# Combination of layer 0: the first choice's row weighted on ScalarE instead of VectorE

## The chip, the core and the metric

The kernel runs on one core of a Trainium2 chip. The metric is the time of one execution on the device in microseconds (us), as the median of several runs. The engines are named as the profile names them: PE (TensorE), DVE (VectorE), ACT (ScalarE), POOL (GpSimd) and SP (SyncE, which only issues transfers here).

## What is computed

The reference is a network of two layers over 4 sequences of 1024 tokens with 256 features. Each layer modulates a normalised input, mixes along the sequence (linear attention in layer 0, a recurrence in layer 1), and then sends every token to its two best of 8 experts. The change lies at the end of layer 0's experts. Cut to that place:

```python
scores, indices = jax.lax.top_k(probs, TOP_K)              # two experts for each token
scores = scores / jnp.sum(scores, axis=-1, keepdims=True)
combined = jnp.einsum('tei,eih,te->th', g * u, down_w, w)  # each choice's result times its weight
...
x = x + gb * _L0_ffn_ref(h, ...)                           # gate of the token's sequence, then the residual
h = _layernorm(x, axis=-1) * (1 + ca) + sa                 # layer 1 starts from statistics of x
```

## The kernel before

The work is written engine by engine in blocks; between two blocks all engines meet. `gated_blocks` computes layer 0's experts and leaves their rows, sorted by expert, in the DRAM tensor `y0`. The next block is `combine` (L2424 and following): it brings each token's two rows back into the tokens' order and adds them to `x`. After it come `layer_stats` (mean and inverse deviation, and a load of layer 1's modulation by SP) and `recurrence`.

In `combine` the 4096 tokens are 32 tiles of 128 tokens by 256 features.

- POOL (L2445) issues two indirect DMAs for each tile, one for each choice, 64 in all. They go round four buffers (`NBUF`) of `y`, so from the fifth tile on POOL first waits for `y_used`, which tells that the tile four places earlier has been read.
- DVE works through the tiles in pairs. For both tiles of a pair it does each step before it goes on to the next step: `TENSOR_SCALAR` (first choice's row times its weight, into `s1`, L2455), `SCALAR_TENSOR_TENSOR` (second choice's row times its weight plus `s1`, L2458, which counts `y_used`), a product with the gate (L2462), the sum with `x` (L2465), and the statistics of `x` (`bn_stats`, L2468). Each step waits on semaphores for the one before. The first step of a tile waits until both of that tile's DMAs have landed.
- After the pairs that begin with tiles 4 and 12, DVE also computes tables for the recurrence (`coefficients`, L1159 and L1162: two `TENSOR_SCALAR` and two `SCALAR_TENSOR_TENSOR` on 128x1024).
- ACT and PE have nothing to do in this block. No scheduler is at work: the order on each engine is the order of the code.

The second step of a pair's second tile, the four products and sums, and the two statistics form one unbroken run on DVE, called the pair's burst below.

Of the kernel before, what the change touches and what calls it, by code (L numbers as in the profile page):

```python
# [16 lines left out]
ACT = mybir.ActivationFunctionType  # L17
ALU = mybir.AluOpType
# [5 lines left out]
NT = TOK // P  # L24
# [36 lines left out]
def counter(n=0):  # L61


    def more(k=1):
        nonlocal n
        n += k
        return n
    return more
# [66 lines left out]
def experts_of(nc, A, env, layer, out=None, then=False):  # L135
    with ExitStack() as st:
# [28 lines left out]
        if layer == 0:  # L165
            own["coef"] = sb("coef", [P, 2, KD, SEQ])
            combine(nc, A, own)
            if then:
                layer_stats(nc, own, 2, [])
                recurrence(nc, A, own)  # L170
        else:
            last_results(nc, own, out)
# [981 lines left out]
def coefficients(dve, env, scratch, k, step, n):  # L1154

    par, rot, coef = (env[q] for q in ("par", "rot", "coef"))
    init_re, init_im = par[:, 2, k:k + 1], par[:, 3, k:k + 1]
    for i, q in enumerate((init_im, init_re)):
        dve.tensor_scalar(scratch[:, i], rot[:, 1, k, 0:SEQ], q, None, ALU.mult).then_inc(step, 1)  # L1159
    dve.wait_ge(step, n(2))  # L1160
    for i, (q, sign) in enumerate(((init_re, ALU.add), (init_im, ALU.subtract))):
        dve.scalar_tensor_tensor(out=coef[:, i, k, :], in0=rot[:, 0, k, 0:SEQ], scalar=q, in1=scratch[:, i],  # L1162
                                 op0=ALU.mult, op1=sign).then_inc(step, 1)
    dve.wait_ge(step, n(2))
# [1259 lines left out]
def combine(nc, A, env):  # L2424

    with ExitStack() as st:
        sb = lambda n, s, dt=F32: st.enter_context(nc.sbuf_tensor("cb0_" + n, s, dt))
        sem = lambda n: st.enter_context(nc.semaphore("cb0_" + n))
        x, modb, weight, get = (env[k] for k in ("x", "modb", "weight", "get"))
        NBUF = 4  # L2430
        y = sb("y", [P, NBUF, 2, D])
        s1 = sb("s1", [P, NBUF, D])
        fetched = [sem(f"fetched{i}") for i in range(NBUF)]
        scratch = sb("scratch", [P, 2, SEQ])
        y_used, step, coef_step = sem("y_used"), sem("step"), sem("coef_step")
        n = counter()
        block = st.enter_context(nc.Block())

        @block.gpsimd
        def _(pool):  # L2440
            for t in range(NT):
                if t >= NBUF:
                    pool.wait_ge(y_used, t - NBUF + 1)
                for c in range(2):
                    pool.indirect_dma_start(y[:, t % NBUF, c, :], None, env["y0"].ap(),  # L2445
                                            bass.IndirectOffsetOnAxis(ap=get[:, c, t:t + 1], axis=0)
                                            ).then_inc(fetched[t % NBUF], 16)

        @block.vector
        def _(dve):  # L2450
            for t in range(0, NT, 2):
                pair = [(i, i % NBUF) for i in (t, t + 1)]
                for i, q in pair:
                    dve.wait_ge(fetched[q], 32 * (i // NBUF + 1))
                    dve.tensor_scalar(s1[:, q], y[:, q, 0], weight[:, 0, i:i + 1], None, ALU.mult).then_inc(step, 1)  # L2455
                for i, q in pair:
                    dve.wait_ge(step, 3 * t + i - t + 1)
                    dve.scalar_tensor_tensor(out=s1[:, q], in0=y[:, q, 1], scalar=weight[:, 1, i:i + 1], in1=s1[:, q],  # L2458
                                             op0=ALU.mult, op1=ALU.add).then_inc(y_used, 1)
                for i, q in pair:  # L2460
                    dve.wait_ge(y_used, i + 1)
                    dve.tensor_tensor(s1[:, q], s1[:, q], modb[:, i // TPB, GATE_B, :], ALU.mult).then_inc(step, 1)  # L2462
                for i, q in pair:
                    dve.wait_ge(step, 3 * t + i - t + 3)
                    dve.tensor_tensor(x[:, i], x[:, i], s1[:, q], ALU.add).then_inc(step, 1)  # L2465
                for i, q in pair:
                    dve.wait_ge(step, 3 * t + i - t + 5)
                    dve.bn_stats(env["stats"][:, i], x[:, i]).then_inc(env["stats_done"], 1)  # L2468
                if t in (4, 12):
                    coefficients(dve, env, scratch, t // 8, coef_step, n)  # L2470
# [66 lines left out]
```

## Time and profile before

| | us |
|---|---|
| median of 3 runs | 2168.33 (2168.32 to 2169.11) |
| the profiled execution's own time | 2164.97 |
| its span | 2163.2 |
| from POOL's first DMA issue of `combine` to the end of its last | 86.0 (1191.35 to 1277.36) |
| busy in that stretch: POOL, DVE, ACT, PE | 66.8, 59.3, 0, 0 |
| PE, DVE, ACT, POOL busy over the whole span | 1578.9, 1306.0, 831.9, 639.3 |

The span is what the profiler saw from the first to the last instruction; the execution's own time has 1.8 us around it. The profiled execution was 3.4 us faster than the median. Busy times are read stage by stage: PE has 73% of the whole span but nothing in `combine`. The table's line on the 86.0 us comes from the timeline; an engine's busy time in the stretch, from the view that sums by stretch.

### The profile page before, as it was taken

To read this page: it belongs to the slowest core of one execution; us is meant where nothing else is said; L and a number is where in the kernel's file an instruction comes from. 1 tells how busy PE (TensorE), PEld (TensorE's weight loads), DVE (VectorE), ACT (ScalarE), POOL (GpSimd) and SP (SyncE) were. 2 spreads that over 40 slices of the span, in tenths; PEclk is the share of its full clock that TensorE was granted. 3 is DMA by queue.
4 is the path that set the end of the run, shared out by engine and by line. 5 is a ranking of instruction groups with operands and counts; after the bars stand their busy time and mean duration, and the time that the engine had idled before them with its cause. 6 is when DMAs were issued, how large, how long until landed. Compare 5 with 4: busy or idle time off the path is not lost. (4 is left out here: it accounts for less than half of the span.)

```text
span 2163.2 us, 26653 instructions
## 1 busy us (share of the span) xinstructions
PE 1578.9 (73%) x8736; PEld 1245.2 (58%) x8736; DVE 1306.0 (60%) x2656; ACT 831.9 (38%) x1437; POOL 639.3 (30%) x426
## 2 busy tenths in 40 slices
PE   2989898964988279999999002253099999999970
PEld 0534343423877268888888001143089999899960
DVE  6366766774666657777775658888234343434455
ACT  0575757562433144545443003021045344435320
POOL 1302020001144624444442744406611011111146
PEclk7888898986999689999999555555589999999985
DMA  6700000000011534444442330012212221222125
GB/s 215 265 1 1 1 0 0 1 1 30 1 39 39 180 132 145 145 145 145 145 145 88 89 125 0 0 40 76 87 65 89 81 79 39 81 73 87 55 80 165
DMA packets 116362, 171.85 MB, mean 79 GB/s; under 512 B 9912, under 2 KB 84024, under 8 KB 116032
## 3 DMA queue, kind: packets, MB, share of 16 engines
q1 hardware_dynamic: 104000, 137.37, 19.2%
q0 software_dynamic: 12288, 33.57, 4.9%
q8 instruction: 37, 0.61, 0.1%
q14 instruction: 37, 0.30, 0.0%
HBM read 108.73 MB, written 62.18 MB: 79 GB/s over the span
## 5 line engine op out<-in xcount | busy, mean ns | idle before, releaser
L2272 PE MATMUL ex_gp<-ex_hT,w_part 128*128 128x432 f32 x1152 | 251.5, 374 | 26.9 <-DVE ex_aT L2376 25.1
L2272 PEld LDWEIGHTS ex_gp<-ex_hT,w_part 128*128 128x128 f32 x1152 | 223.9, 197 | 42.9 <-DVE ex_aT L2376 31.0
L2025 POOL TENSOR_TENSOR w_part<-staging,w_part 128x2048 fp32r<-128x2048 f32 (+1 forms) x44 | 163.2, 3727 | 242.7 <-ACT w_part L2088 242.7
L2301 PE MATMUL ex_yp<-ex_aT,w_part 128*128 128x432 f32 x1152 | 231.7, 360 | 0.0
L2301 PEld LDWEIGHTS ex_yp<-ex_aT,w_part 128*128 128x128 f32 x1152 | 214.7, 188 | 9.1
L2330 ACT ACTIVATE ex_gp<-ex_gp 128x432 f32<-128x432 f32 x192 | 99.7, 519 | 298.2 <-PE ex_gp L2272 298.2
L2376 DVE TENSOR_TENSOR ex_aT<-ex_gp,ex_aT 128x432 fp32r<-128x432 f32 x192 | 114.0, 606 | 137.0 <-ACT ex_aT L2334 137.0
L2238 POOL TENSOR_TENSOR w_part<-staging,w_part 128x2048 fp32r<-128x2048 f32 x14 | 63.7, 4572 | 377.1 <-ACT w_part L2326 377.1
L1436 POOL DMA_INDIRECT slots<-dn_hall,put x128 | 134.8, 1053 | 134.8 <-DVEq L1745 97.7
L2132 DVE TENSOR_TENSOR ex_aT<-ex_a,ex_aT 128x512 fp32r<-128x512 f32 x92 | 160.0, 1740 | 2.3
L2070 PE MATMUL ex_dd<-w_part,ex_aT 128*128 128x256 f32 x1104 | 143.5, 286 | 1.5
L2059 PE MATMUL ex_gp<-ex_hT,w_part 128*128 128x512 f32 x552 | 142.1, 393 | 2.1 <-DVE ex_hT L2121 2.1
L2059 PE MATMUL ex_up<-ex_hT,w_part 128*128 128x512 f32 x552 | 140.7, 390 | 0.0
L2070 PEld LDWEIGHTS ex_dd<-w_part,ex_aT 128*128 128x128 f32 x1104 | 135.0, 191 | 6.1 <-DVE ex_aT L2132 6.0
L2138 DVE TENSOR_TENSOR ex_a<-ex_up,ex_silu 128x512 f32<-128x512 f32 x92 | 63.6, 692 | 101.5 <-ACT ex_silu L2100 96.9
L2384 DVE COPY ex_yT<-ex_yp 128x432 f32<-128x432 f32 x48 | 29.2, 608 | 153.9 <-PE ex_yp L2301 153.9
L2100 ACT ACTIVATE ex_silu<-ex_gp 128x512 f32<-128x512 f32 x92 | 55.0, 598 | 164.6 <-PE ex_up L2059 164.6
L2059 PEld LDWEIGHTS ex_up<-ex_hT,w_part 128*128 128x128 f32 x552 | 104.1, 189 | 21.9
L2059 PEld LDWEIGHTS ex_gp<-ex_hT,w_part 128*128 128x128 f32 x552 | 102.9, 190 | 22.9 <-issue 2.5
L490 POOL TENSOR_TENSOR at_oT<-at_sums,at_den 128x512 f32<-128x512 f32 x16 | 20.9, 1308 | 300.6 <-DVE at_den L943 300.6
L1218 PE MATMUL rc_tp<-ident,rc_h 128*128 128x128 f32 x64 | 15.9, 422 | 125.5 <-ACT rc_h L1245 125.5
L953 DVE TENSOR_SCALAR at_frac<-at_u 128x512 f32<-128x512 f32 x128 | 81.8, 680 | 37.6 <-PE at_u L588 24.8
(307 smaller groups left out, 3142.3 us busy)
## 6 DMA issues: line engine op xcount, KB each, us to landing
slots<-zero SPq DMA_DIRECT2D x70, 256.0 KB, 3.1
staging<-L_ffn_w SPq DMA_DIRECT2D x16, 1024.0 KB, 8.5
staging<-L_ffn_gate_w SPq DMA_DIRECT2D x23, 512.0 KB, 4.8
staging<-L_ffn_up_w SPq DMA_DIRECT2D x23, 512.0 KB, 5.9
staging<-L_ffn_down_w SPq DMA_DIRECT2D x23, 512.0 KB, 6.9
ex_rows<-slots SPq DMA_DIRECT2D x23, 512.0 KB, 3.9
y<-ex_ysb SPq DMA_DIRECT2D x23, 512.0 KB, 3.0
ex_rows<-slots SPq DMA_DIRECT2D x24, 432.0 KB
```

The lines of the kernel that those rows point to most:

```text
L953: dve.tensor_scalar(frac[:, at + i], u[at + i][:, :], ROUND, ROUND, ALU.add, ALU.subtract).then_inc(turn_ready, 1)
L1436: pool.indirect_dma_start(slots, bass.IndirectOffsetOnAxis(ap=put[:, c, t:t + 1], axis=0), hall[:, t, :], None, bounds_check=slots.shape[0 ...
L2025: i = pool.tensor_tensor(w_part[par][:, 1, c], staging[par][:, c], w_part[par][:, 0, c].bitcast(F32), ALU.subtract)
L2059: mm = pe.matmul(to[f % 2][:, :], w[:, pw, c:c + P], hT[:, ph, k, :], start=k == 0 and q == 0, stop=k == KD - 1 and q == 2)
L2070: mm = pe.matmul(dd[t // 2][:, (t % 2) * D:(t % 2 + 1) * D], aT[:, pa, k, t * P:(t + 1) * P], w[:, pw, WIN + k * D:WIN + (k + 1) * D], sta ...
L2132: dve.tensor_tensor(aT[:, 1, f, :], a[:, f % 2], aT[:, 0, f, :].bitcast(F32), ALU.subtract).then_inc(a_done, 1)
L2138: dve.tensor_tensor(a[:, f % 2], upp[f % 2][:, :], silu[:, f % 2], ALU.mult).then_inc(a_ready, 1)
L2238: i = pool.tensor_tensor(w_part[par][:, 1, c], staging[:, c], w_part[par][:, 0, c].bitcast(F32), ALU.subtract)
L2272: mm = pe.matmul(gp[f % NA][:, 0:BLK], w_part[s // NB1 % 2][:, pw, c:c + P], hT[:, ph, k, :], start=k == 0 and q == 0, stop=k == KD - 1 an ...
L2301: mm = pe.matmul(yp[j][:, 0:BLK], w[:, pw, c:c + P], aT[:, pa, k, :], start=k == 0 and q == 0, stop=k == FK - 1 and q == 2)
L2330: act.activation(gp[f % NA][:, 0:BLK], gp[f % NA][:, 0:BLK], ACT.Silu).then_inc(a_ready, 1)
L2376: dve.tensor_tensor(aT[:, 1, f, :], gp[f % NA][:, 0:BLK], aT[:, 0, f, :].bitcast(F32), ALU.subtract).then_inc(a_done, 1)
```

## The change

DVE's first step goes to ACT, as an `activation` with function Copy whose scale is the column of weights. ACT gets a program in this block: for each tile it waits until the tile's DMAs have landed and, from the fifth tile on, until the pair that used the same `s1` buffer has been added to `x`; then it writes `s1` and counts a new semaphore `weighed`. DVE's second step now waits for `weighed` instead of its own first step. The counts of `step` change with that. POOL's program is the same.

```diff
+        @block.scalar
+        def _(act):
+            for t in range(NT):
+                q = t % NBUF
+                act.wait_ge(fetched[q], 32 * (t // NBUF + 1))
+                if t >= NBUF:
+                    act.wait_ge(step, 2 * (t - NBUF - (t - NBUF) % 2) + 4)
+                act.activation(s1[:, q], y[:, q, 0], ACT.Copy, scale=weight[:, 0, t:t + 1]).then_inc(weighed, 1)
+
...
                 for i, q in pair:
-                    dve.wait_ge(fetched[q], 32 * (i // NBUF + 1))
-                    dve.tensor_scalar(s1[:, q], y[:, q, 0], weight[:, 0, i:i + 1], None, ALU.mult).then_inc(step, 1)
-                for i, q in pair:
-                    dve.wait_ge(step, 3 * t + i - t + 1)
+                    dve.wait_ge(weighed, i + 1)
                     dve.scalar_tensor_tensor(out=s1[:, q], in0=y[:, q, 1], scalar=weight[:, 1, i:i + 1], in1=s1[:, q],
                                              op0=ALU.mult, op1=ALU.add).then_inc(y_used, 1)
```

On DVE, the pair ahead of the first tables and the pair behind them read as follows before the change (`cb_s` is `s1`, `cb_y` is `y`):

```order
L2455 TENSOR_SCALAR cb_s<-cb_y,weight 128x256 x2
L2458 SCALAR_TENSOR_TENSOR cb_s<-cb_y,weight,cb_s 128x256 x2
L2462 TENSOR_TENSOR cb_s<-cb_s,modb 128x256 x2
L2465 TENSOR_TENSOR x<-x,cb_s 128x256 x2
L2468 BN_STATS stats<-x 128x6 x2
L1159 TENSOR_SCALAR cb_scratch<-rot,par 128x1024 x2
L1162 SCALAR_TENSOR_TENSOR coef<-rot,par,cb_scratch 128x1024 x2
L2455 TENSOR_SCALAR cb_s<-cb_y,weight 128x256 x2
L2458 SCALAR_TENSOR_TENSOR cb_s<-cb_y,weight,cb_s 128x256 x2
L2462 TENSOR_TENSOR cb_s<-cb_s,modb 128x256 x2
```

The same place on DVE after the change (the lines have moved by a few):

```order
L2464 SCALAR_TENSOR_TENSOR cb_s<-cb_y,weight,cb_s 128x256 x2
L2468 TENSOR_TENSOR cb_s<-cb_s,modb 128x256 x2
L2471 TENSOR_TENSOR x<-x,cb_s 128x256 x2
L2474 BN_STATS stats<-x 128x6 x2
L1159 TENSOR_SCALAR cb_scratch<-rot,par 128x1024 x2
L1162 SCALAR_TENSOR_TENSOR coef<-rot,par,cb_scratch 128x1024 x2
L2464 SCALAR_TENSOR_TENSOR cb_s<-cb_y,weight,cb_s 128x256 x2
L2468 TENSOR_TENSOR cb_s<-cb_s,modb 128x256 x2
```

Each pair has lost its first row, and the rest has kept its order; directly behind the tables there now stands a `SCALAR_TENSOR_TENSOR`.

On ACT, from the end of the experts' block to the start of `recurrence`, after the change:

```order
L2100 ACTIVATE ex_silu<-ex_gp 128x512
L2096 ACTIVATE ex_aT<-ex_a 128x512 x2
L1938 UNCONDITIONAL_BRANCH
L2449 UNCONDITIONAL_BRANCH
L2456 ACTIVATE cb_s<-cb_y,weight 128x256 x32
L2426 UNCONDITIONAL_BRANCH
L1236 UNCONDITIONAL_BRANCH
L1245 ACTIVATE rc_h<-x,rc_shift_n,rstd 128x256 x4
```

The 32 activations and two branches are new there, and no load of a function table stands among them.

## Rows read from the trace of the kernel before

**Rows 1.** Stretches: length, then busy us (instructions) of PE, PEld, DVE, ACT, POOL
```profile
1191.00:1278.00 87.00, 0.00 (x0) 0.00 (x0) 59.25 (x159) 0.00 (x0) 66.81 (x64) 0.50 0.33 95
1278.00:1283.00 5.00, 0.00 (x0) 0.00 (x0) 3.21 (x10) 0.00 (x0) 0.00 (x0) 0.50 0.09 26
```

**Rows 2.** Groups by line, 1185 to 1300: busy us, mean ns | idle before, releasers
```profile
L2445 POOL DMA_INDIRECT cb_y<-y,get x64 | 66.8, 1044 | 45.9 <-PEq L2426 26.7 <-issue 15.5 <-DVE cb_s L2458 3.7
...
L2455 DVE TENSOR_SCALAR cb_s<-cb_y,weight 128x256 f32<-128x256 f32 x32 | 11.1, 352 | 32.6 <-DMA cb_y<-y,get 32.6
```

**Rows 3.** One line's view, POOL's issues: ns min/median/max, and us to landing
```profile
L2445 POOL DMA_INDIRECT cb_y<-y,get x64: 942/956/2423, 1191.3 to 1276.3; - x64
...
DMA to landing us min/median/max: 2.7/2.8/4.2
```

**Rows 4.** Timeline, an ordinary pair (start us, us, engine, line, operation, [idle before])
```profile
1203.14 0.35 DVE L2455 TENSOR_SCALAR cb_s<-cb_y,weight 128x256 f32<-128x256 f32 x1 [1.76 <-DMA cb_y<-y,get]
1203.40 0.88 DVE L2458 SCALAR_TENSOR_TENSOR cb_s<-cb_y,weight,cb_s 128x256 f32<-128x256 f32 x2
1204.06 1.03 POOL L2445 DMA_INDIRECT cb_y<-y,get  x1 [0.30 <-DVE cb_s L2458]
1204.20 0.75 DVE L2462 TENSOR_TENSOR cb_s<-cb_s,modb 128x256 f32<-128x256 f32 x2
...
1205.40 1.04 POOL L2445 DMA_INDIRECT cb_y<-y,get  x1 [0.30 <-issue]
1205.54 0.75 DVE L2468 BATCH_NORM_STATS2 stats<-x 128x6 f32<-128x256 f32 x2
```

**Rows 5.** Timeline around the first tables
```profile
1212.85 2.48 DVE L1162 SCALAR_TENSOR_TENSOR coef<-rot,par,cb_scratch 128x1024 f32<-128x1024 f32 x2
1213.27 1.68 POOL L2445 DMA_INDIRECT cb_y<-y,get  x1 [0.30 <-issue]
...
1215.36 0.62 DVE L2455 TENSOR_SCALAR cb_s<-cb_y,weight 128x256 f32<-128x256 f32 x2
...
1216.50 2.42 POOL L2445 DMA_INDIRECT cb_y<-y,get  x1 [0.30 <-issue]
...
1218.03 0.74 DVE L2468 BATCH_NORM_STATS2 stats<-x 128x6 f32<-128x256 f32 x2
```

**Rows 6.** Timeline, the end of the stage
```profile
1276.33 1.03 POOL L2445 DMA_INDIRECT cb_y<-y,get  x1 [0.30 <-issue]
...
1279.18 0.35 DVE L2455 TENSOR_SCALAR cb_s<-cb_y,weight 128x256 f32<-128x256 f32 x1 [1.70 <-DMA cb_y<-y,get]
...
1282.89 0.35 SPq L327 DMA_DIRECT2D modb<-mod_rows  x1
```

**Rows 7.** One line's view: ACT on 128x256, without and with two column operands
```profile
L1548 ACT ACTIVATE dn_hall<-dn_h x64: 398/401/418, 525.8 to 1498.8; 128x256 f32<-128x256 f32 x32, 128x256 f32 x32
...
L1245 ACT ACTIVATE rc_h<-x,rc_shift_n,rstd x32: 585/592/600, 1293.4 to 1362.5; 128x256 f32<-128x256 f32 x32
```

**Rows 8.** Timeline, ACT hands over to a waiting DVE
```profile
1180.78 0.60 ACT L2100 ACTIVATE ex_silu<-ex_gp 128x512 f32<-128x512 f32 x1 [1.60 <-PE ex_up L2059]
...
1181.41 0.69 DVE L2138 TENSOR_TENSOR ex_a<-ex_up,ex_silu 128x512 f32<-128x512 f32 x1 [1.43 <-ACT ex_silu L2100]
```

**Rows 9.** Timeline, three POOL issues that begin beside a DVE product or sum
```profile
1269.98 0.94 POOL L2445 DMA_INDIRECT cb_y<-y,get  x1 [0.30 <-DVE cb_s L2458]
1269.99 0.78 DVE L2462 TENSOR_TENSOR cb_s<-cb_s,modb 128x256 f32<-128x256 f32 x2
...
2052.71 1.62 POOL L2402 DMA_INDIRECT ring<-y,get  x1 [9.48 <-DVE part L2416]
...
2052.75 0.75 DVE L2421 TENSOR_TENSOR x<-x,part 128x256 f32<-128x256 f32 x2
2053.42 0.87 DVE L2416 SCALAR_TENSOR_TENSOR part<-ring,weight,modb 128x256 f32<-128x256 f32 x2
...
2127.62 0.75 DVE L2421 TENSOR_TENSOR x<-x,part 128x256 f32<-128x256 f32 x2
2127.68 1.18 POOL L2402 DMA_INDIRECT ring<-y,get  x1 [0.30 <-issue]
```

More of the change, by code:

```diff
@@ L2434, in combine @@
         scratch = sb("scratch", [P, 2, SEQ])
-        y_used, step, coef_step = sem("y_used"), sem("step"), sem("coef_step")
+        y_used, weighed, step, coef_step = sem("y_used"), sem("weighed"), sem("step"), sem("coef_step")
         n = counter()
@@ L2463, in _ @@
                 for i, q in pair:
-                    dve.wait_ge(step, 3 * t + i - t + 3)
+                    dve.wait_ge(step, 2 * t + i - t + 1)
                     dve.tensor_tensor(x[:, i], x[:, i], s1[:, q], ALU.add).then_inc(step, 1)
                 for i, q in pair:
-                    dve.wait_ge(step, 3 * t + i - t + 5)
+                    dve.wait_ge(step, 2 * t + i - t + 3)
                     dve.bn_stats(env["stats"][:, i], x[:, i]).then_inc(env["stats_done"], 1)
```

## Prediction

> **What bounds the kernel now.** I read the stage before the page, because an average over the span says nothing of `combine`. The stretch view comes first: in the 87 us of the transfers DVE is busy 59.25 us, POOL 66.81, ACT and PE not at all [rows 1]. So DVE has some 28 us to spare. The view by line says who waits for whom: before its first step DVE sat idle 32.6 us, all of it for `y`'s transfers, while POOL's idle time between issues was 15.5 us of "issue" and 3.7 us behind a DVE row [rows 2]. An issue takes at least 0.942 us and has a gap of 0.30 us before it; the gap is 0.30 us in front of those that name DVE too (3.7 / 0.30, some 12 of the 63) [rows 2, 4], so DVE never holds POOL up through `y_used`. The account closes: 66.8 us busy and 63 gaps of 0.30 to 0.31 us (15.5 + 3.7 = 19.2) are 86.0 us, POOL's first issue to the end of its last. **POOL's 64 issues are the length of the stage.** Its end follows rigidly: the last issue begins at 1276.33, DVE's last first-step at 1279.18, and at 1282.89 SP starts the load that the next layer waits for [rows 6].
>
> One thing of DVE's does reach POOL. 64 issues at the least time would be 64 x 0.942 = 60.3 us; they took 66.8, so **6.5 us are issues that lasted longer**, and the timeline shows beside what. Beside the tables' `SCALAR_TENSOR_TENSOR` an issue took 1.68 us, and one that began just before a run of four products and sums took 2.42 us, ending 0.89 us after that run gave way to the one-input statistics at 1218.03 [rows 5]. Each occurs twice, once at each set of tables: 2 x (0.74 + 1.48) = 4.4 us. The other 2.1 us are spread over the 16 pairs, 0.13 us each: the third issue of a pair waits for the burst's first product (1204.06, 1.03 us, product at 1204.20), the fourth for the statistics (1205.40, 1.04 us, statistics at 1205.54) [rows 4].
>
> **What the change removes.** 32 first steps of 0.352 us, 11.1 us of DVE's busy time [rows 2]. On the path they are worth nothing: DVE's idle time grows instead, and the pace stays POOL's, whose program is unchanged. The cover is POOL's 86 us; were it gone, each step would be worth its pitch of 0.62 - 0.35 = 0.27 us [rows 5].
>
> **What it adds.** 32 activations on an ACT that is idle. No row of this stage shows one with a single column operand; without one it takes 0.401 us, with two 0.592 [rows 7]. I take the middle, 0.50, and keep the ends. 32 x 0.50 = 16 us of 86, at most 19: ACT keeps up. Its wait on `step` asks for a pair that was finished two bursts ago, so the landing ends last. DVE's wait on `weighed` has the whole burst and the tables queued behind it; POOL waits for that burst, but for a tile four places on, which today is no wait at all. The hand-over to DVE costs 0.03 us (1180.78 + 0.60 to 1181.41) [rows 8]. Branches and first instructions on ACT have some 2.7 us, the landing of the first transfer, to hide in [rows 3]; nothing of them is on the path.
>
> **What it moves: the burst.** Count from the landing of the pair's second tile. Now: first step, then the second step of both tiles, then the first product, 1203.14 to 1204.20 = 1.06 us [rows 4]. After: activation 0.50, hand-over 0.03, one second step 0.40 (the other tile's is done by then), so the product begins after 0.93 us, **0.13 us earlier** (0.04 to 0.23 with ACT's ends).
>
> - At the stage's end this is worth -0.13 us, once (-0.04 to -0.23).
> - Beside POOL's third issue it decides who is first. Today the product begins 0.01 to 0.14 us after the issue: 0.14 at 1204.20 (0.09 us lost) [rows 4], 0.01 at 1269.99, where the issue took 0.94 us and lost nothing [rows 9]. After the change it begins somewhere from 0.12 us before the issue to 0.01 after. A product that began 0.06 us before an issue made it last 1.18 us, 0.24 more, until the next one began (2127.62, 2127.68) [rows 9]. The fourth issue then falls beside the statistics and loses nothing, since what it waits for today (1205.40 to 1205.54) is past. If half the pairs lose 0.24 us and half nothing, a pair costs 0.12 us, as much as the 0.13 of today: I take **0**. Ends: all pairs free, -2.1 us; all lose, 16 x 0.24 - 2.1 = +1.7 us.
> - Behind the tables the first steps drop out (1215.36 for two: the second step follows 0.53 us later today), so the burst and its end at the statistics come 0.53 us earlier, and the 2.42 us issue should shrink by that: 2 x -0.5 = **-1.0 us**. Ends: 0, and -3.0 if the whole 1.48 goes twice.
>
> Sum: 0 - 1.0 - 0.13 = -1.1 us, between -5.3 (-2.1 - 3.0 - 0.2) and +1.7. On the profiled execution's 2164.97 us that is 2163.9; the median of the runs shown lies 3.4 us higher, 2168.33, and gives **2167.2 us**.
>
> Two rules bear on this. The Trainium skill (SBUF — State Buffer, "SBUF: two separate sides") says that VectorE, in a two-port mode or with two SBUF inputs, and GpSimd share one port pair which whoever starts first keeps for the whole instruction, and that ScalarE has ports of its own. The trace agrees in the 1.68 us issue, but the 2.42 us one waited through several instructions. By the rule a lost third issue costs at most the rest of one product, the +1.7 us end. The Trainium skill (ScalarE: Activation LUTs, "Rules for kernel authors") puts a plain multiplication on VectorE, which speaks against this change; 0.50 us in place of 0.352 agrees, and would count at the stage's end alone, where the tile left out of the chain outweighs it.
>
> **Rivals.**
>
> 1. *Slower: the third issue waits through the whole burst.* If a lost issue is not let in between two products, it waits for the statistics, four rows of 0.335 us on (1204.20 to 1205.54): 1.34 us and not 0.24 [rows 4]. For it: the 2.42 us issue was passed over at each product and sum [rows 5], and an issue at 2052.71 took 1.62 us, let in at 2053.42 and not between the two sums [rows 9]. Against it: 2127.68 was let in at the first boundary, and it stands, as the bursts after the change would, in a run that started from a wait. Price: half the pairs lost, 8 x 1.34 - 2.1 - 1.1 = +7.5 us, 2175.8; all, 16 x 1.34 - 3.2 = +18 us, 2186.5. It decides from about 6 lost pairs on (6 x 1.34 - 3.2 = +4.8).
> 2. *Faster: the stalls go.* The issue is first in every pair and the stalls behind the tables vanish: -4.5 to -5.3 us, 2163.0 to 2163.8. For it: the 0.94 us issue of rows 9. Against it: the bursts are still there and as long.
> 3. *Faster: DVE was the bound after all*, and 32 x 0.27 = 8.6 us go, 2159.7. Against it stand 32.6 us of idle DVE.
>
> That the change does its work and moves nothing, because the saving falls into idle time, is the forecast itself.
>
> **Chances.** Forecast 0.70 (its own range 2163.5 to 2170), rival 1 0.20, rival 2 0.07, rival 3 0.03. A measurement of this kernel tells about 0.2%, 4.3 us, from no change. Faster by more than that: rivals 2 and 3, 0.10; slower: rival 1, 0.20; within: 0.70. The range goes from rival 2's end, 2163.0, to the half-lost case of rival 1, 2176.0; it leaves out rival 3 and the upper half of rival 1.
>
> **What would show it.** In the changed kernel's profile: POOL's 64 issues still have gaps of 0.30 us and 83 to 88 us from first to last; DVE's wait moves to the second step and grows from 32.6 to about 41 us (32.6 + 32 x 0.27), now behind ACT; ACT's row has 32 instructions of 0.49 to 0.51 us; the first product begins some 0.93 us after the landing. Of the third issues, some should read 0.94 and some about 1.18 us; the two issues behind the tables about 1.9 us. I am wrong if third issues of 2.2 us and more appear (rival 1), if none is above 1.0 us and the mean falls from 1044 to 970 ns (rival 2), or if POOL's gaps grow, which would be a wait for `y_used` that I hold to be free.

## The result, and the profile after

| | before | after |
|---|---|---|
| median, first comparison (11 executions each) | 2168.19 us (2162.90 to 2169.77) | 2157.61 us (2156.30 to 2162.29) |
| ratio, 95% interval | | 0.9962 [0.9950, 0.9973] |
| profiled execution, its span | 2164.97, 2163.2 us | 2162.29, 2160.6 us |
| POOL's first issue to SP's load of `modb` ("the stretch" below) | 91.54 us | 89.01 us |
| POOL's 64 issues: busy, gaps | 66.81, 19.20 us | 64.29, 19.19 us |

The forecast was 2167.2 us and no change that can be measured; the result is 10.6 us faster, 9.6 us under the forecast and below the range. But the two profiled executions differ by 2.7 us, and `combine` by 2.5 us. So there are two questions: why `combine` gained 2.5 us and not 1.1, and where the other 8 us of the medians lie.

The changed kernel's stretches (as [rows 1]) and its groups by line (as [rows 2]):

```profile
1191.00:1278.00 87.00, 0.00 (x0) 0.00 (x0) 51.88 (x130) 16.25 (x32) 64.29 (x64) 0.51 0.34 97
```

```profile
L2445 POOL DMA_INDIRECT cb_y<-y,get x64 | 64.3, 1005 | 45.9 <-PEq L2426 26.7 <-issue 16.1 <-DVE cb_s L2464 3.0
L2456 ACT ACTIVATE cb_s<-cb_y,weight 128x256 f32<-128x256 f32 x32 | 16.2, 508 | 78.1 <-DMA cb_y<-y,get 69.0 <-DVE x L2471 9.1
L2464 DVE SCALAR_TENSOR_TENSOR cb_s<-cb_y,weight,cb_s 128x256 f32<-128x256 f32 x32 | 15.2, 481 | 38.0 <-ACT cb_s L2456 37.8
```

ACT's 32 instructions took 508 ns each and waited for transfers: each began 0.02 us after its tile's landing. The 9.1 us that the row puts down to DVE's sum are such waits too, since those sums had ended 4.1 us or more before. DVE's wait went to the second step and grew from 32.6 to 38.0 us. DVE is 7.4 us less busy in the stretch, but POOL's issues only 2.5 us: the gaps are what they were, and the whole gain is in issues that last less long.

An ordinary pair of the changed kernel, in the timeline (as [rows 4]):

```profile
1203.88 0.51 ACT L2456 ACTIVATE cb_s<-cb_y,weight 128x256 f32<-128x256 f32 x1 [2.14 <-DMA cb_y<-y,get]
1204.42 0.48 DVE L2464 SCALAR_TENSOR_TENSOR cb_s<-cb_y,weight,cb_s 128x256 f32<-128x256 f32 x1 [2.17 <-ACT cb_s L2456]
1204.81 0.94 POOL L2445 DMA_INDIRECT cb_y<-y,get  x1 [0.30 <-issue]
1204.83 0.77 DVE L2468 TENSOR_TENSOR cb_s<-cb_s,modb 128x256 f32<-128x256 f32 x2
...
1206.06 1.03 POOL L2445 DMA_INDIRECT cb_y<-y,get  x1 [0.31 <-issue]
1206.20 0.74 DVE L2474 BATCH_NORM_STATS2 stats<-x 128x6 f32<-128x256 f32 x2
...
1267.94 0.75 DVE L2468 TENSOR_TENSOR cb_s<-cb_s,modb 128x256 f32<-128x256 f32 x2
1267.99 1.18 POOL L2445 DMA_INDIRECT cb_y<-y,get  x1 [0.30 <-issue]
```

The first product comes 0.95 us after ACT starts on the landed row. At 1204.81 the issue was first and took 0.94 us; at 1267.99 the product was first, and the issue took 1.18 us.

The first tables of the changed kernel (as [rows 5]):

```profile
1213.38 2.48 DVE L1162 SCALAR_TENSOR_TENSOR coef<-rot,par,cb_scratch 128x1024 f32<-128x1024 f32 x2
1213.80 1.68 POOL L2445 DMA_INDIRECT cb_y<-y,get  x1 [0.30 <-issue]
1214.08 0.51 ACT L2456 ACTIVATE cb_s<-cb_y,weight 128x256 f32<-128x256 f32 x1 [2.22 <-DMA cb_y<-y,get]
1215.79 0.95 POOL L2445 DMA_INDIRECT cb_y<-y,get  x1 [0.30 <-issue]
1215.90 0.88 DVE L2464 SCALAR_TENSOR_TENSOR cb_s<-cb_y,weight,cb_s 128x256 f32<-128x256 f32 x2
1216.69 0.76 DVE L2468 TENSOR_TENSOR cb_s<-cb_s,modb 128x256 f32<-128x256 f32 x2
1217.04 1.23 POOL L2445 DMA_INDIRECT cb_y<-y,get  x1 [0.30 <-issue]
...
1217.36 0.76 DVE L2471 TENSOR_TENSOR x<-x,cb_s 128x256 f32<-128x256 f32 x2
1218.03 0.75 DVE L2474 BATCH_NORM_STATS2 stats<-x 128x6 f32<-128x256 f32 x2
```

ACT works beside the tables, so DVE starts on second steps at once. The issue that took 2.42 us [rows 5] began here 0.35 us behind the first product, not 0.18 us ahead of it. It ended 0.91 us after the first sum began, not 0.89 us after the statistics: 1.23 us. At the second tables the long issues are gone too; the longest there takes 1.32 us.

### The profile page after: what moved, and what is told of

It reads as the page before. It is cut to its first block and busy times, and to the rows that moved or that the text cites. A ratio compares the mean times of both kernels' runs of the same rounds, so it can differ in the third digit from the quotient of the medians.

```text
span 2160.6 us, 26681 instructions
## 1 busy us (share of the span) xinstructions
PE 1578.2 (73%) x8736; PEld 1244.1 (58%) x8736; DVE 1298.2 (60%) x2624; ACT 848.6 (39%) x1469; POOL 636.8 (29%) x426
```

## The experiments

Each kernel's stretch is from its profiled execution; the ratio is against the kernel before on the same chip. POOL's 64 issues fall into 16 groups of four, one for each pair of tiles. A *lost issue* is the third issue of a group at 2.2 us or more. Of the 16 third issues 13 are counted: the very first, with no work of DVE beside it, and the two at the tables are left out. Each row of the table has one profiled execution.

| kernel | stretch us | lost | ratio, 95% interval |
|---|---|---|---|
| before | 91.54 | 0 | |
| before again (b_again) | 91.76 | 0 | 1.0006 [0.9995, 1.0017] |
| before (b_third) | 96.75 | 4 | 1.0005 [0.9993, 1.0017] |
| before (b_look1; b_look2) | 91.80; 94.26 | 0; 2 | one execution each |
| after | 89.01 | 0 | 0.9962 [0.9950, 0.9973] |
| after again (a_again) | 89.07 | 0 | 0.9984 [0.9973, 0.9994] |
| after (a_third) | 88.92 | 0 | 0.9982 [0.9972, 0.9993] |
| first step left out (b_drop) | 87.18 | 0 | 0.9988 [0.9972, 1.0003] |
| ACT for the 2 pairs behind tables (a_two) | 89.06 | 0 | 0.9980 [0.9967, 0.9993] |
| separate landings, DVE (b_split) | 89.68 | 0 | 1.0004 [0.9991, 1.0018] |
| separate landings, ACT (a_split) | 87.13 | 0 | 0.9983 [0.9968, 0.9997] |
| tables spread (a_spread) | 89.43 | 0 | 0.9983 [0.9967, 0.9999] |
| separate landings and spread (a_split_spread; best_again) | 86.43; 86.62 | 0; 0 | 0.9971 [0.9954, 0.9987]; 0.9976 [0.9963, 0.9988] |
| after, ACT later (a_late; a_later) | 89.39; 90.62 | 0; 0 | 0.9982 [0.9968, 0.9997]; 0.9996 [0.9983, 1.0008] |
| before, DVE later (b_late) | 107.31 | 13 | 1.0046 [1.0029, 1.0063] |
| second steps together (a_pair) | 90.71 | 0 | 1.0002 [0.9988, 1.0015] |

**Both kernels again, and what lies outside `combine`.** No edit.

> The kernel before, unchanged, for a second profile of it. Theory A (the length of combine is set by POOL's 64 issues, and all that the change alters is how long they last): the stage from the first issue to SP's load is 91.5 us again within 0.5, with two issues of 1.68 and two of 2.42 us, and what the median gains beyond 2.5 us must come from elsewhere. Theory B (executions of the kernel before differ in combine itself, and the profiled one was a lucky one): in this profile the stage takes 95 us or more, with further issues above 2 us.

> The changed kernel, unchanged, for a second profile and more times. Theory A: the stage takes 89.0 us again within 0.7, and an execution at the fast end (2156 us) differs from the profiled one (2162 us) in other stages. Theory B: the stage is shorter, 84 us or so, in an execution at the fast end. Ratio to before 0.995 to 0.997 by both.

`combine` repeats to 0.3 us, but the ratio does not: 0.9984 and not 0.9962. The two profiled executions of the changed kernel are 8.0 us apart (spans 2160.6 and 2152.6), and `combine` is the same in both to 0.1 us: the attention of layer 0, long before the change in time, took 461.3 us in one and 456.9 in the other, and layer 1's experts 537.2 and 533.7. The kernel before does the same, as its two further executions show.

**More executions of both.** No edit.

> The kernel before, unchanged, as its own measure: 0.9990 to 1.0010 of the kernel before. If the time outside combine differs from execution to execution whatever the kernel, its profiled execution may show attention at either length (456 to 457 or 460 to 461 us), with combine at 91.5 to 91.8 us from POOL's first issue to SP's load of modb all the same.

> The changed kernel, unchanged. Combine alone gives 2.6 us, 0.9988 of the kernel before. If the 5 to 6 us beyond that of the first comparison are chance of the executions outside combine, the ratio lies at 0.998 to 0.9995 again and the stretch at 89.0 us; if the change makes the stages around it shorter each time, the ratio is 0.995 to 0.997.

> The kernel before, unchanged, one execution stage by stage. Edge theory: combine is 91.5 to 91.8 us with no long issue at an ordinary pair, or 93 to 99 us with one to five of them, and the whole execution differs accordingly; attention is 456 to 457 or 460 to 462 us whatever combine does.

> The kernel before, unchanged, once more: as b_look1. Where combine is 91.5 to 91.8 us and attention 460 to 462 us, the whole execution takes 2164 to 2166 us; 3 to 5 us more with long issues at ordinary pairs; 3 to 5 us less with attention at 456 to 457 us.

POOL's issues in b_look1, b_look2 and b_third (the view of one line: minimum, median and maximum in ns, first to last), and for b_look1 and b_look2 the stretch of the attention (columns as [rows 1]):

```profile
L2445 POOL DMA_INDIRECT cb_y<-y,get x64: 942/962/2419, 1186.1 to 1271.3; - x64
...
47.00:510.00 463.00, 384.95 (x2304) 180.57 (x2304) 297.96 (x498) 268.33 (x457) 69.07 (x64) 0.88 0.09 34
```

```profile
L2445 POOL DMA_INDIRECT cb_y<-y,get x64: 942/952/2424, 1191.8 to 1279.5; - x64
...
47.00:510.00 463.00, 389.64 (x2304) 183.56 (x2304) 293.29 (x478) 268.18 (x457) 69.13 (x64) 0.87 0.09 34
```

```profile
L2445 POOL DMA_INDIRECT cb_y<-y,get x64: 945/950/2422, 1192.4 to 1282.6; - x64
```

The kernel before has two sources of scatter. One is the attention: 2304 matmuls in both, busy 384.95 us at a granted clock of 0.88 and 389.64 at 0.87 (means over its two levels, 1.2 and 2.4 GHz). It makes some 4.5 of the 5.7 us by which `combine` begins earlier in one execution (1186.1) than in the other (1191.8); the rest was there before the attention began. The changed kernel shows both lengths too, so this is not the change's. The other is `combine` itself: 85.2 us from first to last issue in b_look1, 87.7 in b_look2 and 90.2 in b_third. For b_third 91.5 to 91.8 us of stretch had been expected; its 96.75 are the case that b_again's expectation called theory B. The timeline of b_third shows why:

```profile
1222.06 0.88 DVE L2458 SCALAR_TENSOR_TENSOR cb_s<-cb_y,weight,cb_s 128x256 f32<-128x256 f32 x2
1222.71 2.39 POOL L2445 DMA_INDIRECT cb_y<-y,get  x1 [0.30 <-DVE cb_s L2458]
1222.85 0.76 DVE L2462 TENSOR_TENSOR cb_s<-cb_s,modb 128x256 f32<-128x256 f32 x2
1223.52 0.76 DVE L2465 TENSOR_TENSOR x<-x,cb_s 128x256 f32<-128x256 f32 x2
1224.19 0.75 DVE L2468 BATCH_NORM_STATS2 stats<-x 128x6 f32<-128x256 f32 x2
```

This is an ordinary pair, the issue begins 0.14 us ahead of the first product as in [rows 4], and yet it waits through both products and both sums and ends 0.91 us after the statistics began: 2.39 us in place of 1.03. It is the first rival's mechanism, in the kernel *before*. Four such issues in b_third and two in b_look2 make 5.2 and 2.7 us. In five executions of the kernel before 6 of 65 third issues were lost; in five of kernels with all first steps on ACT (three of the changed kernel, a_late, a_later) 0 of 65. The whole times, most of them without a profile, fit this: 31 of 162 executions of the kernel before took more than 2166.5 us, and none of 35 of the changed kernel took more than 2162.83.

**The first step left out.** The weight of the first choice is missing from the result.

```diff
-                    dve.tensor_scalar(s1[:, q], y[:, q, 0], weight[:, 0, i:i + 1], None, ALU.mult).then_inc(step, 1)
...
-                    dve.scalar_tensor_tensor(..., in1=s1[:, q],
+                    dve.scalar_tensor_tensor(..., in1=y[:, q, 0],
```

> The kernel before with the first step left out and nothing on ACT: the second step takes the first choice's row unweighted, so that weight is missing from the result. DVE has the same load as after the change, and the burst starts 0.5 us earlier than after it. If DVE's load is what counts: as the changed kernel, ratio 0.996. If the phase counts: the third issue begins some 0.5 us behind the first product, inside the run of products and sums, and waits for the next boundary (1.1 to 1.3 us) or for the statistics (1.6 to 1.7 us, then 8 us slower than the changed kernel).

87.18 us, 1.8 us under the changed kernel with the same work on DVE but an earlier burst. Neither wait that the expectation named came: the third issues took 0.94 to 1.10 us, the fourth 0.95, the ones behind the tables 1.22. The whole time (0.9988, interval up to 1.0003) does not show the gain.

**ACT later by a small instruction.** One more activation of 16 columns ahead of each, into a tile that nothing reads.

```diff
+                act.activation(spare[:, t], weight[:, 0, 0:16], ACT.Copy)
                 act.activation(s1[:, q], y[:, q, 0], ACT.Copy, scale=weight[:, 0, t:t + 1]).then_inc(weighed, 1)
```

> The changed kernel with one more small activation (16 columns, into a tile of its own) ahead of each of the 32, so that the burst starts 0.1 to 0.2 us later. If the phase of the burst against POOL's issues decides the stalls, the first product stands 0.05 to 0.2 us behind the third issue again, as before the change: third issues of 0.95 to 1.06 us and none of 1.18, fourth ones of 1.03. The stage then takes 89 us within 1 (-2.5 us against before) since the two stalls behind the tables stay shortened. If DVE's lighter load were the gain, nothing changes against the changed kernel.

The issues of 1.18 us at ordinary pairs are gone, since the product now comes behind the issue; the fourth issues wait 0.09 us instead. In sum +0.3 us: the ordinary pair is near a balance, as the forecast had it.

**Is it the burst's time or DVE's load?** Each choice's landing gets a semaphore, with the first step on DVE (b_split) and on ACT (a_split):

```diff
-                                            ).then_inc(fetched[t % NBUF], 16)
+                                            ).then_inc((fetched, second)[c][t % NBUF], 16)
...
-                    dve.wait_ge(fetched[q], 32 * (i // NBUF + 1))
+                    dve.wait_ge(fetched[q], 16 * (i // NBUF + 1))
...
+                    dve.wait_ge(second[q], 16 * (i // NBUF + 1))
```

> The kernel before, ACT idle as there; only the two landings of a tile get semaphores of their own, so that DVE's first step waits for the first choice's transfer alone and only the second step for the second's. What is weighed: the change gained its 2.5 us in combine because the pair's burst starts at another time beside POOL's issues (phase), or because DVE has 16 us less to do (load). Phase theory: DVE's own first step is then hidden like ACT's, the burst starts about 0.5 us earlier, at the landing of the second choice as in the run that left the first step out (87.2 us there from POOL's first issue to SP's load of modb); this kernel comes to 87.2 to 89 us although DVE does all that it did before, and the issues of 2.42 us behind the tables are gone. Load theory: DVE is as busy as before, so the tables' long issues stay at 1.68 and 2.42 us and the stretch at 91 to 92 us. Whole execution: 0.998 to 1.000 of the kernel before.

> The changed kernel with the same two semaphores: ACT's first step waits for the first choice's transfer alone, DVE's second step for ACT and for the second choice's. Phase theory: the second step starts at the landing of the second choice, as where the first step was left out (87.18 us there from POOL's first issue to SP's load of modb, its third issues 0.96 to 1.03 us); 87 to 87.5 us, against 89.0 of the changed kernel. Load theory: DVE's work is the changed kernel's to an instruction, so the stretch stays at 88.8 to 89.3 us. Whole execution: 0.997 to 0.9995 of the kernel before.

Both count. With DVE doing all it did before, the earlier burst alone gave 2 us in the stage (89.68), though its whole time shows none (1.0004): 0.5 us lie at ordinary pairs, and the 1.68 us issues are gone. But the issue behind the tables stayed at 2.42 us, and there lie the 2.5 us to a_split. First b_split, then a_split, behind the first tables:

```profile
1214.96 0.62 DVE L2456 TENSOR_SCALAR cb_s<-cb_y,weight 128x256 f32<-128x256 f32 x2
1215.49 0.88 DVE L2460 SCALAR_TENSOR_TENSOR cb_s<-cb_y,weight,cb_s 128x256 f32<-128x256 f32 x2
1216.10 2.42 POOL L2446 DMA_INDIRECT cb_y<-y,get  x1 [0.30 <-issue]
1216.29 0.75 DVE L2464 TENSOR_TENSOR cb_s<-cb_s,modb 128x256 f32<-128x256 f32 x2
```

```profile
1214.57 0.88 DVE L2466 SCALAR_TENSOR_TENSOR cb_s<-cb_y,weight,cb_s 128x256 f32<-128x256 f32 x2
...
1215.37 0.75 DVE L2470 TENSOR_TENSOR cb_s<-cb_s,modb 128x256 f32<-128x256 f32 x2
1215.71 1.23 POOL L2446 DMA_INDIRECT cb_y<-y,get  x1 [0.30 <-issue]
```

Where DVE has two first steps to make up, the issue meets the second step; where ACT has made them up, it meets a product and is let in ahead of the sums.

**ACT for four tiles alone.**

```diff
+            for t in behind:                      # behind = (6, 14): the pairs behind the tables
+                for i in (t, t + 1):
...
+                    act.activation(s1[:, q], y[:, q, 0], ACT.Copy, scale=weight[:, 0, i:i + 1]).then_inc(weighed, 1)
```

> The kernel before, in which ACT does the first step for two pairs alone, those right behind the two blocks of tables (tiles 6, 7 and 14, 15: 4 of 32 instructions). Theory: what the change gained is the issue of 2.42 us behind each block, which begins while DVE's second step runs when DVE has first to make up the first step, and while its products run when ACT has made that up beside the tables. Then these four instructions give nearly all of it: the two issues fall from 2.42 to 1.0 to 1.3 us each and the stretch from POOL's first issue to SP's load of modb from 91.6 to 88.6 to 89.6 us. Rival: the gain is spread over all pairs (burst phase, DVE's 16 us); then four of 32 give at most 0.5 us and the stretch stays at 91 us or more. Whole execution: 0.998 to 1.0 of the kernel before.

The issue behind the first tables and the one behind the second, each 2.42 us in the kernel before:

```profile
1216.89 0.76 DVE L2480 TENSOR_TENSOR cb_s<-cb_s,modb 128x256 f32<-128x256 f32 x2
1217.24 1.23 POOL L2447 DMA_INDIRECT cb_y<-y,get  x1 [0.30 <-issue]
1217.56 0.76 DVE L2483 TENSOR_TENSOR x<-x,cb_s 128x256 f32<-128x256 f32 x2
...
1238.36 0.79 DVE L2480 TENSOR_TENSOR cb_s<-cb_s,modb 128x256 f32<-128x256 f32 x2
1238.69 0.94 POOL L2447 DMA_INDIRECT cb_y<-y,get  x1 [0.30 <-issue]
```

This settles the 2.5 us: 4 of the 32 instructions give all of it, 89.06 us. The two issues took 1.23 and 0.94 us in place of 2.42 each, 2.7 us. The other 28 activations gain nothing in an execution without lost issues. Whether they keep issues from being lost is not shown: at its ordinary pairs DVE does the first steps as in the kernel before, yet none of ten executions took more than 2163.31 us, and the ratio is the changed kernel's (0.9980 and 0.9982). In the same comparison 7 of 35 executions of the kernel before took more than 2166.5 us, so ten could have missed the losses by chance.

**The tables spread**, one instruction behind each of eight pairs, without and with separate landings:

```diff
-                if t in (4, 12):
-                    coefficients(dve, env, scratch, t // 8, coef_step, n)
+                if 4 <= t < 20:
+                    next(tables)
```

> The changed kernel with the eight instructions that make the recurrence's tables placed one behind each of eight pairs (tiles 4 to 18) instead of four in a row behind two pairs. Theory that a block of four holds up POOL through the late buffers and that this is all that the tables cost: the 1.5 to 2.1 us by which the issues at the tables exceed 0.944 us fall to about 0.5, no issue takes 1.3 us or more, and the stretch from POOL's first issue to SP's load of modb comes to 87.4 to 88.2 us. Rival: each 128x1024 instruction holds up the issue beside it whatever stands next to it, so eight issues of about 1.2 us take the place of the few long ones, and the stretch stays at 89 us or grows to 90.5. Whole execution: 0.997 to 0.9998 of the kernel before.

> The changed kernel with both: a semaphore for each choice's landing and the tables' eight instructions one behind each of eight pairs. If the two gains are separate and phase explains them, the stretch from POOL's first issue to SP's load of modb comes to 85.8 to 86.8 us, near what 64 issues of 0.944 us with gaps of 0.305 us and the 5.5 us of the end give (85.2 us). If the spread instructions collide with an earlier burst, it stays at 87 to 88.5 us. Whole execution: 0.996 to 0.9985 of the kernel before.

> The changed kernel with a semaphore for each choice's landing and the tables' instructions one behind each of eight pairs, a second time, to set it beside the kernel before and the changed kernel on one chip: 86.4 us from POOL's first issue to SP's load of modb, 2.6 us under the changed kernel and 5.2 us under the kernel before; whole execution 0.9965 to 0.9985 of the kernel before and under the changed kernel's in the same comparison.

Alone, the rival held: no issue took 1.68 us, but four took 1.29 to 1.32 and the stretch is 89.43 us. In the timeline of a_spread:

```profile
1215.19 0.74 DVE L2491 BATCH_NORM_STATS2 stats<-x 128x6 f32<-128x256 f32 x2
1215.39 1.31 POOL L2461 DMA_INDIRECT cb_y<-y,get  x1 [0.30 <-issue]
...
1215.85 0.73 DVE L2447 TENSOR_SCALAR cb_scratch<-rot,par 128x1024 f32<-128x1024 f32 x1
```

With the earlier burst the fourth issue is in before the table's instruction, and none takes over 1.12 us: 86.43 and 86.62 us, 5 us under the kernel before and 2.3 under a_third. In whole executions best_again and a_third (0.9976 and 0.9982) are not told apart.

**Is a lost issue a matter of where the burst stands?** One small DVE instruction ahead of each first step (b_late), or two on ACT (a_later):

```diff
+                    dve.tensor_scalar(spare[:, i], weight[:, 0, 0:16], weight[:, 0, i:i + 1], None, ALU.mult)
                     dve.tensor_scalar(s1[:, q], y[:, q, 0], weight[:, 0, i:i + 1], None, ALU.mult).then_inc(step, 1)
```

> The kernel before with one more instruction on DVE ahead of each first step (16 columns, into a tile that nothing reads), so that each pair's burst starts some 0.06 to 0.1 us later beside POOL's issues. In the profiles so far a third issue of an ordinary pair that begins up to 0.17 us before the pair's first product takes 0.94 to 1.07 us in all but four of some hundred cases, and an issue that begins 0.177 to 0.187 us before it takes 2.42 us in seven of seven. Edge theory: the kernel before stands just inside that edge (0.01 to 0.15 us), so a tenth of a microsecond carries at least four of the twelve ordinary third issues over it; each costs 1.35 us, and the stretch from POOL's first issue to SP's load of modb grows from 91.6 to 97 to 108 us. Rival: the four losses of that one execution were chance and have nothing to do with phase; then 92 to 93.5 us. Whole execution: 1.002 to 1.007 of the kernel before by the edge theory, 1.000 to 1.001 by the rival.

> The changed kernel with two more instructions of 16 columns on ACT ahead of each of its own, so that the burst starts some 0.2 to 0.25 us later (one such instruction moved it by 0.1 us and cost 0.3 us in all). The changed kernel's third issues begin between 0.08 us behind and 0.1 us ahead of the first product; moved by 0.2 us many begin 0.17 us or more ahead. Edge theory: at least four issues at ordinary pairs take 2.2 us or more, though DVE has nothing of the first step, and the stretch grows from 89.0 to 94.5 to 106 us. Rival: what is lost at the edge belongs to DVE's own first step; then it stays at 89 to 90.5 us. Whole execution: 1.001 to 1.006 of the kernel before by the edge theory, 0.998 to 0.9995 by the rival.

An ordinary pair of b_late, then one of a_later:

```profile
1205.31 0.88 DVE L2460 SCALAR_TENSOR_TENSOR cb_s<-cb_y,weight,cb_s 128x256 f32<-128x256 f32 x2
1205.84 2.50 POOL L2446 DMA_INDIRECT cb_y<-y,get  x1 [0.30 <-DVE cb_s L2460]
1206.10 0.75 DVE L2464 TENSOR_TENSOR cb_s<-cb_s,modb 128x256 f32<-128x256 f32 x2
```

```profile
1204.06 0.48 DVE L2467 SCALAR_TENSOR_TENSOR cb_s<-cb_y,weight,cb_s 128x256 f32<-128x256 f32 x1 [2.24 <-ACT cb_s L2459]
1204.23 1.14 POOL L2446 DMA_INDIRECT cb_y<-y,get  x1 [0.30 <-issue]
1204.46 0.76 DVE L2471 TENSOR_TENSOR cb_s<-cb_s,modb 128x256 f32<-128x256 f32 x2
```

The profiled execution of b_late lost all 13 and took 15.6 us more in `combine`. Its lost issues took 2.27 to 2.52 us, 1.3 to 1.6 more than the least time of an issue; rival 1 had 1.34. The other three executions took 7.7 to 10.1 us less in all (2172.61 to 2175.01, against 2182.71), so they presumably lost fewer. But the edge at 0.17 us, which the expectations asked about, does not hold. In a_later issues that began 0.19, 0.23, 0.24 and 0.30 us ahead of the product were let in; in b_late issues 0.03 and 0.07 us ahead were lost, and in b_look1 one at 0.23 was not. The distance alone does not decide.

**The two second steps one right behind the other, without DVE's first step**: a_split, with both waiting for a small instruction on ACT behind the pair's last landing.

```diff
+                if t % 2:
+                    act.wait_ge(second[q], 16 * (t // NBUF + 1))
+                    act.activation(spare[:, t], weight[:, 0, 0:16], ACT.Copy).then_inc(late, 1)
...
+                    dve.wait_ge(late, t // 2 + 1)
```

> The changed kernel with a semaphore for each choice's landing, and a small instruction on ACT (16 columns) behind the landing of each pair's last row, for which both second steps of the pair wait. So DVE does no first step, but the two second steps run one right behind the other, as in the kernel before, and the third issue should begin 0 to 0.2 us ahead of the first product, as there. If back-to-back second steps are what lets an issue be passed over, two or more of the twelve ordinary third issues take 2.2 us or more, the two behind the tables may take 2.42 us, and the stretch from POOL's first issue to SP's load of modb is 92 us or more, in some executions 2164 us and above in all. If DVE's own first step has to stand in the burst too, no third issue takes above 1.25 us, the stretch is 89 to 90.5 us, and the whole execution stays under 2163.5 us.

Inconclusive. The profiled execution lost none of 13, at 0.15 to 0.28 us ahead of the product, which speaks for DVE's own first step. But 7 of 10 whole executions were above 2163.5 us, up to 2168.24, which the expectation had for the other case; they have no profile.

## Why the prediction was wrong

- **Right: what bounds the stage.** POOL's 63 gaps came to 19.19 or 19.20 us in every kernel, so no wait for `y_used` ever grew. DVE was busy 7.4 us less, and its wait, now behind ACT, grew by 5.4 us to 38.0 (the forecast had 41). So rival 3, whose 2159.7 us comes nearest to the result, is not what happened: DVE still waits, and POOL's gaps stayed.
- **Right: ACT's price and the moved burst.** 508 ns against 0.50 us, the product 0.95 us after the landing against 0.93. Of the third issues some took 0.94 and some 1.18 us, as foreseen.
- **Right: ordinary pairs at 0.** What the third and fourth issues of the 13 groups exceed 0.944 us by came to 1.70, 1.92 and 1.98 us in the executions of the kernel before without a lost issue, and to 2.37, 1.77 and 1.48 us in the three of the changed kernel. Rival 2, by which no third issue is above 1.0 us, fell with the 1.18 us issues.
- **Missed in size: "Behind the tables the first steps drop out".** The issue was to shrink with the burst, 2.42 to about 1.9, because I kept its release at the statistics and moved only the clock. What moved is the instruction that it meets, and with that its release: 1.23 or 0.94 us. a_two shows -2.6 us for this term (89.06 against 91.7, the mean of the executions without a lost issue), where -1.0 was taken and -3.0 was the end. With this term right the forecast would have been 2165.7 us, still 8.1 over the result.
- **Missed: the stage's end, -0.13.** It is 0. SP's load came 5.52 to 5.53 us after the end of the last issue in all 19 profiled executions, b_drop's too, where the last tile has no first step. So DVE's first step is not on that path; what is, stays open.
- **The step that failed: "the median of the runs shown lies 3.4 us higher, 2168.33, and gives 2167.2 us".** It carried the distance between profiled execution and median over unchanged, as if it lay in work that the change leaves alone. Two profiled executions of the kernel before that took 2168.82 and 2170.01 us show where such time can lie: 2.7 and 5.2 us of it are lost issues in `combine`, of which the changed kernel showed none in three profiles (0 of 39, against 6 of 65). Counted from the profiled execution, which had none, 2164.97 - 2.6 = 2162.4 us, and the changed kernel's profiled execution took 2162.29. I had the mechanism and its price, and looked for it only in the kernel after (rival 1, 0.20), though the median was the sign that the kernel before might have it.
- **What the first comparison adds on top.** 8 of its 11 executions of the kernel before took over 2166 us, where lost issues put b_look2 and b_third. 7 of 11 of the changed kernel took 2156.3 to 2158.2 us, where the profiled one's 2162.29 comes to with an attention 4.4 us shorter (2157.9). Luck probably has a part in this, of the executions or of the chip: in the later comparisons 52 of 151 executions of the kernel before took less than 2162.5 us, and here none did; 6 of 24 of the changed kernel took at most 2158.15, and here 7 of 11. Of these 22 executions only the one of 2162.29 us has a profile, so how the 10.6 us divide is not shown. The later comparisons give 0.9984 and 0.9982, 2.5 and 3.6 us between medians. All executions together are 4.2 us apart (2164.8 of 162, 2160.6 of 35).
- **The rule on the ports.** By the Trainium skill (SBUF — State Buffer, "SBUF: two separate sides") whoever starts first keeps the shared pair for the whole instruction, so an issue would wait for the rest of one. That holds for 1.18, 1.23 and 1.68 us. The lost issues waited through four whole instructions and began while DVE was at its second step; there the measurement decides.

## What to carry over

When the profiled execution and the median differ, ask in which stage that difference lies before it is added to a forecast: profile more executions, since a change can remove a loss that the one profile does not show. Where two engines meet beside one another, a shift does not scale a wait; it changes which instruction is met, so price the wait by the instruction now met. Before 32 operations go to another engine, find the few whose place matters: four gave all that 32 did in executions without a lost issue, and an earlier start by separate semaphores gave another 1.9 us in the stage.

## What the chip showed that I had not expected

- The same program, at the same distance of 0.14 us between issue and product, takes 1.03 or 2.39 us for an issue (1204.06 in [rows 4]; 1222.71 in b_third). What decides is open: b_late's extra instruction on DVE made it 13 of 13, and no kernel with all first steps on ACT showed one in a profile.
- A 16-column instruction on DVE, ahead of each of 32 steps on an engine that is idle a third of the time, cost 15.6 us in the profiled stretch, 0.49 us apiece, though one takes 0.245 us on average.
- Attention takes 456.5 to 457.0 or 460.6 to 461.5 us with an unchanged program, with nothing between in 19 executions, and PE's busy time there goes with the granted clock, 385 us at 0.88 and 390 at 0.87.
